# Sums of gate and up weight quarters: from HBM scratch to VectorE beside the matmuls

**Profile.** The page is one execution under the profiler, slowest core; times in us unless marked ns, Lnnn a source line. Parts: engine busy times, 40 slices in busy tenths (PEclk is TensorE's granted clock), DMA queues, the critical chain, the costliest instruction groups (busy, mean ns, idle before and its releaser), DMA issues.

```text
span 4213.8 us, 63833 instructions; the slowest of 8 cores (4156.1 to 4213.8 us)
## 1 busy us (share of the span) xinstructions
PE 3853.8 (91%) x23680; PEld 2012.8 (48%) x23680; DVE 2140.1 (51%) x3447; ACT 1291.8 (31%) x1434; POOL 462.7 (11%) x785
## 2 busy tenths in 40 slices
PE   7995899888789669998999999999999999999996
PEld 3453566555456446533444444444444444444442
DVE  1452455555456345544734635536635447346357
ACT  0004888777578557411011011010121110110110
POOL 1110111111111111000010010010010000110100
PEclk9997988999899889998999999999999999999998
DMA  9879999899999997487555556557587455555554
GB/s 164 229 226 256 240 279 272 244 263 290 200 274 281 199 194 229 138 232 215 158 140 158 149 149 170 142 146 226 158 232 208 138 154 158 149 152 155 156 160 150
DMA packets 218972, 825.18 MB, mean 196 GB/s; under 512 B 84144, under 2 KB 84144, under 8 KB 170160
## 3 DMA queue, kind: packets, MB, share of 16 engines
q0 software_dynamic: 130896, 714.13, 61.5%
q1 hardware_dynamic: 87776, 106.98, 11.6%
HBM read 764.41 MB, written 175.11 MB: 223 GB/s over the span
## 4 chain that ended last, share of the span: by engine, by line
PE 68%; DMA 19%; DVE 8%; issue 3%; another core or an unknown queue 1%; DVEq 0%; POOL 0%; ACT 0%; POOLq 0%; ACTq 0%; SPq 0%
PE oa L645 13%; PE stB L645 13%; PE stA L645 9%; DMA wsg_hbm<-PR 8%; DMA wsd_hbm<-PR 7%; DVE PR L815 5%; PE stA L656 4%; PE stB L656 4%; PE oa L656 4%; PE oa L543 3%; PE stB L527 2%; PE stA L527 2%; DMA PX<-wsg_hbm 2%; PE stB L584 2%; PE wop L656 2%
## 5 line engine op out<-in xcount | busy, mean ns | idle before, releaser
L815 DVE TENSOR_TENSOR PR<-PR 128x512 bf16<-128x512 f32 x680 | 420.7, 685 | 420.2 <-DMA wsg_hbm<-PR 192.9
L733 ACT ACTIVATE PX<-stB 128x1024 bf16<-128x1024 f32 x512 | 524.0, 1024 | 263.6 <-PE stB L584 244.1
L543 PEld LDWEIGHTS oa<-VB,PX 128*128 128x128 bf16 x6144 | 457.0, 102 | 290.9 <-issue 94.8
L543 PE MATMUL oa<-VB,PX 128*128 128x129 bf16 x6144 | 543.9, 227 | 22.0 <-issue 21.8
L733 ACT ACTIVATE PX<-stA 128x1024 bf16<-128x1024 f32 x512 | 524.1, 1024 | 121.3 <-PE stA L584 99.0
L746 ACT ACTIVATE PX<-stA 128x512 f32<-128x512 f32 x64 | 38.2, 597 | 1478.7 <-PE stA L645 1478.7
L553 PE MATMUL oy<-VB,PX 128*128 128x129 bf16 x2048 | 276.7, 230 | 187.3 <-DVE PX L879 187.1
L584 PE MATMUL stA<-QHY,KB 128*128 128x512 bf16 x1024 | 323.6, 399 | 3.8 <-ACT PX L733 2.3
L584 PE MATMUL stB<-QHY,KB 128*128 128x512 bf16 x1024 | 324.1, 400 | 0.7 <-ACT PX L733 0.2
L571 PE MATMUL wop<-WB,QHY 128*128 128x512 bf16 x768 | 294.4, 396 | 32.1 <-DVE PX L862 32.1
L645 PE MATMUL stB<-PR,PX 128*128 128x512 bf16 x1024 | 246.2, 384 | 13.8 <-DVE PX L931 13.8
(11 more groups left out here) (187 smaller groups left out, 4790.7 us busy)
## 6 DMA issues: line engine op xcount, KB each, us to landing
PX<-wsg_hbm POOLq DMA_DIRECT2D x128, 1280.0 KB, 9.4
PR<-wp_h POOLq DMA_DIRECT2D x136, 1024.0 KB, 11.8
wsg_hbm<-PR POOLq DMA_DIRECT2D x128, 640.0 KB, 8.8
PX<-wsd_hbm POOLq DMA_DIRECT2D x80, 1024.0 KB, 6.2
PX<-wpg_h POOLq DMA_DIRECT2D x128, 512.0 KB, 6.5
PX<-wp_h POOLq DMA_DIRECT2D x56, 1024.0 KB, 12.0
wsd_hbm<-PR POOLq DMA_DIRECT2D x64, 640.0 KB, 9.8
PX<-wpd_h POOLq DMA_DIRECT2D x32, 1024.0 KB, 9.0
```

Of the source, the lines that this page charges most:

```text
L543: mm = e.matmul(oa2[idx % 2][:, g * 130: g * 130 + 129], ex(gp, sub * 512 + g * 128, sub * 512 + (g + 1) * 128), vn_ap(t), start=(t == 0 a ...
L733: e.activation(ex(gp, 0, 1024), st2[p % 2][:, :], AF.Exp, scale=SCALE).then_inc(S["s_exp"], 1)
L815: ins = e.tensor_tensor(prep_out(hu, c), prep_buf(hu, a * 512, (a + 1) * 512), prep_buf(hu, b * 512, (b + 1) * 512), op)
```

**Timings so far.**

| | before |
|---|---|
| device time, median of 3 (lowest to highest) | 4240.29 us (4239.86 to 4249.12) |
| the profiled execution's own time | 4215.46 us |
| span of its slowest core, core 5 | 4213.8 us |
| PE, DVE, ACT busy | 3853.8, 2140.1, 1291.8 us |
| 0 to 325 us (projections) | PE busy 289.49 us, granted clock 0.97, DMA share 0.88 |
| 430 to 1720 us (attention) | PE busy 1094.32 us, ACT 951 activations, DVE busy 663.77 us, clock 0.90, DMA share 0.95 |
| 2100 to 4213 us (feed-forward) | PE busy 2062.30 us, DVE busy 1114.83 us, clock 0.99, DMA share 0.58 |
| first head evacuation: wait of PE oy L553 for DVE PX L879 | 46.5 us |

**Computes.**

```python
def attn(Q_input, Wq, Wk, Wv, Wo):           # B, S, D = 2, 2048, 2048; H, HD = 16, 128
    b, s, _ = Q_input.shape                  # called with x of (4, 4096, 2048), float32
    Q = (Q_input @ Wq).reshape(b, s, H, HD)
    K = Q_input @ Wk                         # one K and one V head for all 16 heads
    V = Q_input @ Wv
    scores = jnp.einsum('bshd,btd->bhst', Q, K) * SCALE
    attn = jax.nn.softmax(scores, axis=-1)
    head_out = jnp.einsum('bhst,btd->bshd', attn, V)
    return head_out.reshape(b, s, H * HD) @ Wo

def ffn(x, w_gate, w_up, w_down):            # DIM_IN 2048, DIM_HIDDEN 8192
    gate = jnp.einsum('bsd,hd->bsh', x, w_gate)
    up = jnp.einsum('bsd,hd->bsh', x, w_up)
    return jnp.einsum('bsh,dh->bsd', jax.nn.silu(gate) * up, w_down)

x = layernorm(x + attn(x, Wq, Wk, Wv, Wo))
x = layernorm(x + ffn(x, w_gate, w_up, w_down))
```

**Change tried.** Gate and up weights are no longer summed ahead. Their four quarters are loaded for each set into its place of the ring (`wgu_h`, two transfers), and VectorE makes the sums there for the set after the one that runs (`wsum`): three of 128x1024 and one of 128x2048, in bf16, in both passes over the groups. The order within a ring place changes (`gu_base` places of 9216 columns hold quarters 22 and 11, the five sums, and quarters 12 and 21). Only the 64 half blocks of the down sums are still made ahead and kept in HBM; they begin once Wo is being loaded, one for each head, with four heads having a second. Some of the buffers of the activations move to make room. Cut to its core:

```diff
...
 
-NPREP = 96
+NPREP = 32
 NHALF = 2 * NPREP
-PREP0 = 23
 
...
 DN_ORDER = (4, 5, 2, 3, 6, 1, 7)
-GU_COMBO = {1: 0, 2: 1, 5: 2, 6: 3, 7: 4}
+GU_SUM = {5: 0, 1: 1, 2: 2, 7: 3, 6: 4}
 DN_COMBO = {1: 0, 3: 1, 4: 2, 6: 3, 7: 4}
-GU_OPS = ((0, 3, ALU.add), (2, 3, ALU.add), (0, 1, ALU.add), (2, 0, ALU.subtract), (1, 3, ALU.subtract))
 DN_OPS = ((0, 3, ALU.add), (1, 3, ALU.subtract), (2, 0, ALU.subtract), (0, 1, ALU.add), (2, 3, ALU.add))
...
 
-        Y1B = PX[:, 16384:18432]
+        Y1B = PX[:, 20480:22528]
 
         def prep_buf(hu, a, c):
-            sl = in_slot(hu)
-            if sl == 2:
-                return PXf[:, 9216 + a:9216 + c]
-            return PRf[:, sl * 2048 + a:sl * 2048 + c]
+            o = (hu % 2) * 2048
+            return PRf[:, o + a:o + c]
 
...
             o = gu_base(qq, s)
-            if m in GU_COMBO:
-                o += 2048 + (k // 4) * 2560 + GU_COMBO[m] * 512 + (k % 4) * 128
+            if m in GU_SUM:
+                o += 2048 + GU_SUM[m] * 1024 + k * 128
             else:
...
                             wp_h[u * 128:(u + 1) * 128, hf * 2048:(hf + 1) * 2048]
-                            ).then_inc(S["d_pi%d" % in_slot(hu)], 16)
+                            ).then_inc(S["d_pi%d" % (hu % 2)], 16)
 
...
                 u, hf = divmod(hu, 2)
-                q, r = divmod(u, 24)
+                q, r = divmod(u, 8)
+                dcp, kk = divmod(r, 4)
                 e.wait_ge(S["s_pp"], hu + 1)
                 o = 8192 + (hu % 2) * 2560
-                if r < 16:
-                    g = (q * 16 + r) * 2 + hf
-                    e.dma_start(wsg_hbm[g * 128:(g + 1) * 128, :], PR[:, o:o + 2560]
-                                ).then_inc(S["d_po%d" % (hu % 2)], 16)
-                else:
-                    dcp, kk = divmod(r - 16, 4)
-                    src = AP(PR, o, [[13312, 128], [512, 5], [1, 512]])
-                    dst = AP(wsd_hbm, (q * 2 + dcp) * 5 * 524288 + (2 * kk + hf) * 512,
-                             [[4096, 128], [524288, 5], [1, 512]])
-                    e.dma_start(dst, src).then_inc(S["d_po%d" % (hu % 2)], 16)
-                prep_load(hu + 2 if hu < 22 else hu + 3)
+                src = AP(PR, o, [[13312, 128], [512, 5], [1, 512]])
+                dst = AP(wsd_hbm, (q * 2 + dcp) * 5 * 524288 + (2 * kk + hf) * 512,
+                         [[4096, 128], [524288, 5], [1, 512]])
+                e.dma_start(dst, src).then_inc(S["d_po%d" % (hu % 2)], 16)
+                prep_load(hu + 2)
 
...
             chunk(4)
-            prep_load(0)
-            prep_load(1)
-            for hu in range(0, 5):
-                prep_store(hu)
             chunk(5)
             chunk(6)
-            for hu in range(5, 13):
-                prep_store(hu)
             chunk(7)
-            for hu in range(13, 21):
-                prep_store(hu)
             e.wait_ge(S["s_q"], 64)
...
                             wo_h[j * 128:(j + 1) * 128, :]).then_inc(S["d_wo"], 16)
-            prep_store(21)
-            e.wait_ge(S["s_v"], 8)
-            prep_load(24)
-            for hu in range(22, NHALF):
+            prep_load(0)
+            prep_load(1)
+            for hu in range(NHALF):
                 prep_store(hu)
 
-            def gu_load(qq, s):
-                q = qq % 4
-                o = gu_base(qq, s)
-                g = q * 16 + s
-                ps = (s + qq) % 2
-                e.dma_start(PX[:, o:o + 2048], wpg_h[g * 128:(g + 1) * 128, :]
-                            ).then_inc(S["d_wp%d" % ps], 16)
-                src = AP(wsg_hbm, g * 2 * 128 * 2560, [[2560, 128], [128 * 2560, 2], [1, 2560]])
-                dst = AP(PX, o + 2048, [[22528, 128], [2560, 2], [1, 2560]])
-                e.dma_start(dst, src).then_inc(S["d_wc%d" % ps], 16)
+            def gu_load(qq, s, a):
+                g = (qq % 4) * 16 + s
+                o = gu_base(qq, s) + (7168 if a else 0)
+                e.dma_start(PX[:, o:o + 2048],
+                            wgu_h[g * 128:(g + 1) * 128, a * 2048:(a + 1) * 2048]
+                            ).then_inc(S["d_w%s%d" % ("pt"[a], (s + qq) % 2)], 16)
 
...
 
-            for po in ("d_po0", "d_po1"):
-                e.wait_ge(S[po], 16 * (NHALF // 2))
             for qq in range(8):
                 for s in range(16):
+                    st = qq * 16 + s
                     if s >= 2:
-                        e.wait_ge(S["s_gu"], gu_done(qq, s - 2, 6))
+                        e.wait_ge(S["s_ws"], 4 * (st - 1))
+                        gu_load(qq, s, 1)
+                        e.wait_ge(S["s_gu"], gu_done(qq, s - 2, 4))
+                        gu_load(qq, s, 0)
                     elif qq >= 1:
                         e.wait_ge(S["s_dn"], dn_done(qq * 2 - 1, 4 if s == 0 else 6, 3))
+                        gu_load(qq, s, 0)
+                        if s == 0 and qq % 2 == 0:
+                            e.wait_ge(S["s_dn"], dn_done(qq * 2 - 1, 5, 3))
+                        gu_load(qq, s, 1)
                     elif s == 0:
...
                             e.wait_ge(S["d_oT%d" % i], 16 * 16)
+                        gu_load(qq, s, 0)
+                        e.wait_ge(S["s_y1b"], 13)
+                        e.wait_ge(S["d_y1f0"], 16 * 7)
+                        gu_load(qq, s, 1)
                     else:
                         e.wait_ge(S["s_y1b"], 14)
-                        e.wait_ge(S["d_y1f0"], 16 * 7)
                         e.wait_ge(S["d_y1f1"], 16 * 7)
-                    gu_load(qq, s)
+                        gu_load(qq, s, 0)
+                        gu_load(qq, s, 1)
                 for i in range(14):
+                    if qq == 0 and i == 0:
+                        e.wait_ge(S["d_po0"], 16 * (NHALF // 2))
+                        e.wait_ge(S["d_po1"], 16 * (NHALF // 2))
                     if i < 2:
                         e.wait_ge(S["s_gu"], gu_done(qq, 14, 6))
+                        e.wait_ge(S["s_ws"], 4 * (qq * 16 + 16))
                     elif i < 4:
...
                     elif m == 5:
-                        e.wait_ge(S["d_wc%d" % ps], 16 * (qq * 8 + s // 2 + 1))
+                        e.wait_ge(S["s_ws"], 4 * st + 1)
                         if pair >= 1:
...
                     elif m == 1:
+                        e.wait_ge(S["s_ws"], 4 * st + 2)
                         if pair >= 1:
...
                     elif m == 2:
+                        e.wait_ge(S["s_ws"], 4 * st + 3)
                         e.wait_ge(S["s_b1"], st + 1)
...
                     elif m == 7:
+                        e.wait_ge(S["s_ws"], 4 * st + 4)
                         e.wait_ge(S["s_z"], st + 1)
...
                     e.wait_ge(S["s_gu"], g0)
+                    if pair >= 1:
+                        e.wait_ge(S["s_g11"], pair)
                     e.activation(DT[0], bank[1], AF.Copy).then_inc(S["s_b1"], 1)
...
 
-            def prep_op(hu, c):
-                ops = GU_OPS if (hu // 2) % 24 < 16 else DN_OPS
-                a, b, op = ops[c]
+            def prep(hu):
+                e.wait_ge(S["d_pi%d" % (hu % 2)], 16 * (hu // 2 + 1))
+                if hu >= 2:
+                    e.wait_ge(S["d_po%d" % (hu % 2)], 16 * (hu // 2))
+                for c in range(5):
+                    a, b, op = DN_OPS[c]
+                    ins = e.tensor_tensor(prep_out(hu, c), prep_buf(hu, a * 512, (a + 1) * 512),
+                                          prep_buf(hu, b * 512, (b + 1) * 512), op)
+                ins.then_inc(S["s_pp"], 1)
+
+            def wsum(qq, s, c):
+                o = gu_base(qq, s)
+                a22, a11, a12 = PX[:, o:o + 1024], PX[:, o + 1024:o + 2048], PX[:, o + 7168:o + 8192]
+                a21 = PX[:, o + 8192:o + 9216]
+                out = PX[:, o + 2048 + c * 1024:o + 3072 + c * 1024]
                 if c == 0:
-                    e.wait_ge(S["d_pi%d" % in_slot(hu)], 16 * in_count(hu))
-                    if hu >= 2:
-                        e.wait_ge(S["d_po%d" % (hu % 2)], 16 * (hu // 2))
-                ins = e.tensor_tensor(prep_out(hu, c), prep_buf(hu, a * 512, (a + 1) * 512),
-                                      prep_buf(hu, b * 512, (b + 1) * 512), op)
-                if c == 4:
-                    ins.then_inc(S["s_pp"], 1)
+                    n = 16 * (qq * 8 + s // 2 + 1)
+                    e.wait_ge(S["d_wt%d" % ((s + qq) % 2)], n)
+                    e.wait_ge(S["d_wp%d" % ((s + qq) % 2)], n)
+                    e.tensor_tensor(out, a11, a12, ALU.add).then_inc(S["s_ws"], 1)
+                elif c == 1:
+                    e.tensor_tensor(out, a11, a22, ALU.add).then_inc(S["s_ws"], 1)
+                elif c == 2:
+                    e.tensor_tensor(out, a21, a22, ALU.add).then_inc(S["s_ws"], 1)
+                else:
+                    e.tensor_tensor(PX[:, o + 5120:o + 7168], PX[:, o + 7168:o + 9216],
+                                    PX[:, o:o + 2048], ALU.subtract).then_inc(S["s_ws"], 1)
```

(59 more changed lines are left out.)

**Effect.** Change in run time: -7.3%.

The changed kernel takes 3931.32 us (median of 4 runs, lowest 3928.47) against 4240.07 us; the ratio is 0.9269, 95% interval 0.9246 to 0.9291.

What follows compares the result with a forecast made beforehand. The prediction took attention to be held by a queue behind in-order VectorE, and the feed-forward part by TensorE. From 4240 us it took 215 (attention) and 20 (projections) and added 15 (feed-forward): 4020 us, between 3980 and 4075.

Steps and rivals of the forecast that it cites:

- The forecast's mechanism: Attention: in-order VectorE waits for stores of earlier sums, 239.5 us for wsg_hbm alone; TensorE idles 130.4 us for head evacuations.
- the pace of a pair: Attention, 430 to 1720 us: 951 exponentials go from 1.36 to 1.13 us each, 1075 us in all, 215 us less.
- The allowance for dips: Attention: 1.13 us a pair estimated, against 1.06 seen in the end without sums, with the clock still dipping at times.
- The feed-forward part: Bound by TensorE, 12.1 us a set; VectorE's 7.7 us fits; first sets and those after down parts cost 15 us.
- The wait at the first head: Near 330 us: the wait of 46.5 us stays, because the first sums still queue behind the load of Wo.
- The projections: They lose the sums between their evacuations and some traffic: about 20 us less.
- The strongest case against: Feed-forward sums hold evacuations 2 us in 128 sets, 256 us; attention gives back only 160: about 4335 us; slower: chance 0.03.

Runs made afterwards that it cites:

- the traffic alone: Changed kernel with all 192 half blocks loaded and constants stored, no weight sums on VectorE; ratio 0.9671 to the kernel before, span 4097.7 us.
- the traffic alone with the transposing reads moved: Against the traffic alone: 32 transposing reads of first layer norm rows and five activation sums issued after attention; ratio 0.9414 to the kernel before.

**Why the forecast of 4020 us was wrong.**

**The direction and the place were right.** The forecast said that the gain is in attention, where evacuations of VectorE stood behind weight sums. The main cause of the outcome is the work that left attention: 128 of 192 half blocks of weight sums, each a 1 MB load, five VectorE sums and a 640 KB store, that kept the DMA engines at a share of 0.94 and 242 GB/s. With that work alone put back, and the new feed-forward part kept, the kernel was at 1.0003 of the time before (0.9971 to 1.0036).

**The forecast's mechanism is in the traces, but it is not the only one that this traffic has.** The forecast laid TensorE's idle time to VectorE: in order, it stands before a weight sum until the store of an earlier one has landed, and the evacuation behind it waits. Of the 272 us, 123 lie in the first 36 heads (16 pairs each). There the traffic without any sums costs 19 us and the extra sums without traffic 13 us, so about 90 us come only from both together, which is that wait. It is also seen alone: moving the changed kernel's first sums four heads later took away a single wait of 38.4 us and made the span 38.7 us shorter.

The other 149 us lie in the last 27 heads. In the kernel before VectorE waited there 199.8 us for stores of sums (128.8 and 71.0 us for the two kinds) and once, 11.7 us, for the transpose of a head output, so the forecast's wait leads there too. But the traffic alone, with VectorE making no sum at all, cost even 214 us in these heads, 33 of them at a wait for the last stores. The rest came mostly by a way that the forecast did not name: DMA reads that transpose the first layer norm's rows were slow under full traffic (ten took 68.6 us), the transposes of head outputs stood behind them in one queue, and two head evacuations waited 67.3 and 71.7 us for those. With the reads moved behind attention, traffic and all, attention took 1116 us in place of 1309 us. In the kernel before, the stores of gate and up sums landed in 20.3 us at the median from 1375 to 1606 us, where such reads were under way, and in 8.8 us over the whole run; whether the reads made them late, and how much of the 149 us that would be, was not tested.

The Trainium skill, "DMA: Bandwidth & Descriptors", section "Queues, rings and completion order", says that each DMA engine takes turns between the queues it has work for, packet by packet. The longer landing of SyncE's transposes beside GpSimd's bulk transfers agrees with it (2.4 to 17.1 us); no run here shows the turns themselves.

**The step that failed: the pace of a pair.** The forecast read 1.06 us a pair in the last head of the kernel before, where no sums were left, and took 1.13, "with the clock still dipping at times". Measured were 1.07 us (1071.7 us for 1002 pairs) at a granted clock of 1.00, the full 2.4 GHz. The same sum with 1.07 gives 1290 - 951 x 1.07 = 272 us in place of 215, which is what the stage gave. The allowance for dips was the error: with 194 us of idle time gone the mean clock went from 0.91 to 1.00, and it was 0.99 under full traffic with little idle time (the traffic alone with the transposing reads moved), so this traffic by itself does not lower it. One low stretch of the kernel before did not go with idle time and stays unexplained: 160 us at 0.81 with TensorE busy 156 of them, on two of the eight cores. Core 1, which had no such stretch, had a span of 4213.5 us against 4213.8, so the result does not hang on it. That 1.06 came so near the mean was luck: the last head runs at a pace of its own. The three heads ahead of it, without sums or waits, took 1.10 us a pair in both kernels, and the first 15 heads of the changed kernel, without the products with Wo, 0.97; the mean of all is 1.07.

**The smaller terms.** The feed-forward part was put at 15 us more and took 2 us more: the sums were busy 3.3 us a set (2.9 forecast), late quarters held VectorE 34 us in all, and TensorE waited 4.1 us for a quarter and 4.2 us for a first sum. The wait at the first head was taken to stay at 46.5 us; it fell to 38.4 us, and the start of attention behind it moved 8 us in all; why it fell was not tested. The projections were to gain 20 us and gained 6: TensorE's longest waits there were for input chunks, and they stayed (21.6 us before, 22.2 us after). And the profile of before came from an execution 25 us under the median, so terms read from its span were subtracted from a longer time. Added up, pace 57, feed-forward part 13, projections and first wait -14 + 8 and the profile's execution 25 make 89 us, the miss between 4020 and 3931.

**The strongest case against** was 2 us of held evacuations in each of 128 sets. It did not come: TensorE was idle 79 us in the feed-forward part after and 77 us before, and the same stage that was to give back 160 us gave 272. The Trainium skill, "VectorE: DVE Perf Modes", section "The perf-mode tier table", gives about 1224 ns for a bf16 sum of 2048 columns from and to SBUF, twice the rate of float32. This trace agrees: 1217 ns; 0.69 us for 512 float32 columns against 0.68 us for 1024 bf16 ones.

**What to carry to other kernels.**

Work that is made early "in the shadow" of another stage is not free once its transfers fill the DMA engines (here a share of 0.94): look at the DMA share of the stage, and at the small transfers and the in-order engine that the stage itself needs. With the gate and up sums in it the feed-forward part grew by 2 us only, at a DMA share of 0.60, in pieces of 0.7 to 1.2 us between evacuations. When the waits of a stage go, take its new pace from stretches that have none and do the same work as the rest (here heads with and heads without the Wo products), clock included, and add an allowance for clock dips only where a stretch without waits shows them.

**What the runs showed of the hardware that was not expected.**

- The cost of traffic was a step, with the transposing reads in it. In the kernels that made no weight sums, attention took 20 us more than the 1076 us of the changed kernel at a DMA share of 0.89 (227 GB/s), and another 212 us at 1.06 (258 GB/s), 33 of these at a wait for the last stores. With the transposing reads moved away a share of 1.02 cost 40 us. Where transposes ran under the full traffic the rate itself fell, from 288 GB/s with the transposing reads moved away to 258 GB/s with them.
- In the kernel before, core 5's clock stood at 0.81 from about 540 to 700 us, between its levels of 1.2 and 2.4 GHz as ten-microsecond means show it, with TensorE busy 7.8 to 10 of each 10 us, behind a slice that was idle for 6. Core 4 of the same die showed 0.81 too (550 to 700 us), cores 6 and 7 of it 0.93 to 1.00 (550 to 700 us). Rows of core 5 (columns as above):

```profile
530.00:540.00 10.00, 3.83 (x39) 2.57 (x37) 4.45 (x11) 4.27 (x5) 2.00 (x3) 0.81 0.92 325
540.00:550.00 10.00, 10.00 (x92) 6.86 (x90) 5.95 (x10) 7.91 (x9) 1.93 (x5) 0.81 0.99 232
550.00:560.00 10.00, 10.00 (x96) 7.02 (x94) 5.11 (x11) 9.46 (x10) 2.08 (x4) 0.81 0.99 322
```

What holds the clock there was not tried.
